# Two convolutions of a four-layer network laid out by column parity and four rows, with a normalise on GpSimd and a moved ScalarE step

## The chip, the cores and the metric

The kernel runs on 1 core of one Trainium2 chip, in one launch. The metric is the device time of that launch in microseconds (us).

## The reference

Input `x` is fp32 [32, 16, 256, 256] (samples, channels, height, width). Four residual layers follow, each with a group normalisation `gn` (8 groups) in front:

```
x = x + conv0(gn(x))     # 3x3, zero padding; weights mixed per sample: softmax over 4 experts
x = x + conv1(gn(x))     # 3x3, circular: fft2, product with the kernel's spectrum, inverse
x = x + conv2(gn(x))     # rfftn, 3x3 complex convolution over the spectrum, bias, irfftn
x = x + conv3(gn(x))     # activations quantised with one scale, int8 weights, bias
```

The expert weights of `conv0` come from the sample's pooled mean through two small products, a relu and a softmax. `conv1` is computed here as a direct convolution with wrap-around. The layers are run one after the other over all 32 samples, through the DRAM tensors `x1`, `x2` and `x3`.

## The kernel before, in words

**Layout.** A sample has 16 channels of 256x256. The 128 partitions hold (channel, row within a block of R=8 rows); the free dimension holds NB=32 blocks of W=256 columns. A quad is CB=4 blocks, so a sample has 8 quads (NQ) of [128, 1024] elements. One PSUM bank takes two blocks, 512 columns, so a quad fills two banks.

**The two fp16 convolutions** (`convolution`, names c_...; circular for the second). A 3x3 convolution is a sum of products with 128x128 banded weights `wt`, one for each of three column shifts; the taps that reach the block above or below come from `hp`, a copy of each block's outermost rows. fp32 accuracy comes from splitting x and the weights in a high and a low fp16 part: high x high, high x low and low x high. In `conv` (L516) a bank takes 9 matmuls of 512 (or 510) columns from `xp` and then 3 (L524) from `hp`, whose partitions hold high, low and high parts side by side so that one matmul does all three products. In the second convolution `row_sums` (L460) also adds up each quad's rows into `c_psu` for the next layer's edge terms, 12 matmuls of 256 columns with 64-column weights, in pairs that write the lower and the upper half of the partitions; once per sample `carry` (L481) makes six small fp32 products of those sums.

Every engine runs its own hand-written order of quads, held together by semaphores. ScalarE (`high`, L604) writes the high part; DVE (`low`) writes the normalised fp32 tile `xf` (L738, first convolution; in the second ScalarE writes it, L603) and then the low part (L742); SP copies four halo DMAs per quad (L367), ScalarE's queue two more (`upper_halos`); PE follows; DVE (`results`, four quads behind) adds x and leaves PSUM (L760), and takes statistics (L766); ScalarE's queue stores (L620). In the first convolution ScalarE also sums the next sample's input (L572, L573).

**Weights of the first convolution.** For each sample, at quad 2 of DVE's order, `mix_experts` forms `acc` [128, 768] (L721, then three L724), ScalarE rounds it to fp16 (L563), and GpSimd (POOL) writes the low parts with L424 and L428. PE's first bank of the sample waits for the latter.

**The frequency layer** (names fl_...) runs 16 steps of two blocks per sample. ScalarE's order in a step is: `high` (L1199), `normalise` of the step two ahead (L1243, which waits for a load), `spectra` (L1204), `mixed` (L1211), the store. GpSimd folds (L1283) and makes a low part (L1289); SP issues the transposing DMA (L1079) and two loads (L1073); PE does the transform (L1109, 24 matmuls with 64-column weights in pairs), the mixing (L1124, 48 matmuls, half of 128 and half of 64 columns) and the inverse (L1139, L1143). The transform of a step waits until DVE (L1316) has emptied the one PSUM buffer of the step before. Three of the 16 steps carry an edge product each, for which ScalarE waits.

**The quantised convolution** (names qc_...) does 6 bf16 matmuls per bank (L1593, L1597).

## Time and profile before

| | us |
|---|---|
| median of 3 runs | 6747.09 (6745.23 to 6748.85) |
| the profiled execution | 6749.51 |
| its span on the core | 6747.7 |
| PE busy | 6135.5 (91%) |
| DVE busy | 5123.9 (76%) |
| ACT busy | 3628.9 (54%) |
| POOL busy | 1528.0 (23%) |

The span is the time from the first to the last instruction in one profiled execution; 1.8 us lie around it. Engines: PE is TensorE, DVE VectorE, ACT ScalarE, POOL GpSimd. The four layers follow one another, so each engine's share is an average over four stages that have different limits: the stages have to be read apart. In a timeline row the first number is the start and the second the length from the first instruction's start to the last one's end; matmuls overlap, so the time that a group of them costs is the distance from its start to the start of the next.

### The profile page before, as it was taken

The numbers are of one execution on the slowest core, as the hardware profiler recorded it, in microseconds if no ns is written. First come the engines' busy times: TensorE is split into PE (matmuls) and PEld (weight loads), VectorE is DVE, ScalarE is ACT, GpSimd is POOL, SyncE is SP. The second block draws the span as 40 slices with busy tenths as digits, with TensorE's granted clock in tenths as the row PEclk, the third lists the DMA queues.
The fourth block names the chain that finished last, engine by engine and source line by source line (L and its number), as shares of the span: only waits on it lengthen the run. The fifth ranks groups of instructions, "written<-read, shape, count | busy, mean of one in ns | idle before, by whom it ended". The sixth has DMA issues, their size and how long they took to land. (4 is left out here: it accounts for less than half of the span.)

```text
span 6747.7 us, 181498 instructions
## 1 busy us (share of the span) xinstructions
PE 6135.5 (91%) x63602; PEld 3846.9 (57%) x63602; DVE 5123.9 (76%) x8004; ACT 3628.9 (54%) x5338; POOL 1528.0 (23%) x1692
## 2 busy tenths in 40 slices
PE   5999999996999999999089999999999999969998
PEld 2444444442444444444078888888888888833333
DVE  5999899995666666655768777787878788878888
ACT  5666666643444444443145555555555555558888
POOL 2000000001000000000345555455555555500000
PEclk9999999998999999999589999999999999989999
DMA  5666666654666666664067777787777787879999
GB/s 176 222 215 219 222 217 214 221 187 156 204 201 198 202 203 198 200 201 164 2 153 167 160 160 161 159 166 156 168 158 163 159 169 164 170 251 369 371 371 347
DMA packets 1011933, 1342.99 MB, mean 199 GB/s; under 512 B 652781, under 2 KB 658159, under 8 KB 1010927
## 3 DMA queue, kind: packets, MB, share of 16 engines
q1 hardware_dynamic: 861806, 897.60, 49.7%
q10 hardware_dynamic: 149504, 437.14, 20.0%
q8 instruction: 385, 6.31, 0.4%
q14 instruction: 238, 1.94, 0.1%
HBM read 543.31 MB, written 536.87 MB: 160 GB/s over the span
## 5 line engine op out<-in xcount | busy, mean ns | idle before, releaser
L516 PE MATMUL c_ps<-c_xp,c_wt 128*128 128x512 f16 (+1 forms) x9216 | 2182.1, 382 | 143.6 <-DMA c_hp<-c_xp 74.0
L516 PEld LDWEIGHTS c_ps<-c_xp,c_wt 128*128 128x128 f16 x9216 | 894.1, 98 | 1241.3 <-issue 184.0
L1124 PE MATMUL fl_pm<-mix,fl_z 128*128 128x128 f16 (+1 forms) x24576 | 1150.0, 207 | 2.0 <-issue 2.0
L1124 PEld LDWEIGHTS fl_pm<-mix,fl_z 128*128 128x128 f16 x24576 | 1094.8, 99 | 59.2 <-issue 15.9
L760 DVE SCALAR_TENSOR_TENSOR c_ys<-c_ps,c_xs 128x512 f32<-128x512 f32 x1024 | 684.2, 686 | 536.0 <-PE c_ps L524 535.1
L524 PE MATMUL c_ps<-c_hp,c_wt 96*128 96x512 f16 (+1 forms) x3072 | 843.3, 383 | 0.0
L1139 PE MATMUL fl_pi<-fl_idft,fl_yt 128*128 128x256 f16 x6144 | 813.5, 273 | 0.0
L1289 POOL TENSOR_TENSOR fl_xp<-fl_sd,fl_xp 128x512 f16<-128x512 f32 x512 | 594.7, 1162 | 912.9 <-ACT fl_xp L1199 912.0
L1283 POOL TENSOR_TENSOR fl_sd<-fl_xn 128x256 f32<-128x256 f32 x1024 | 724.6, 729 | 302.6 <-ACT fl_xn L1243 232.1
L742 DVE TENSOR_TENSOR c_xp<-c_xf,c_xp 128x1024 f16<-128x1024 f32 x512 | 624.7, 1220 | 181.8 <-ACT c_xp L606 131.9
L766 DVE BATCH_NORM_STATS2 c_stats<-c_ys 128x6 f32<-128x512 f32 x1024 | 653.4, 680 | 0.0
L603 ACT ACTIVATE c_xf<-c_xs,par 128x1024 f32<-128x1024 f32 x256 | 317.8, 1241 | 532.0 <-DVE c_ys L760 249.4
L1139 PEld LDWEIGHTS fl_pi<-fl_idft,fl_yt 128*128 128x128 f16 x6144 | 566.7, 98 | 59.1 <-DVE fl_yt L1316 0.2
L1243 ACT ACTIVATE fl_xn<-fl_xs,pars 128x512 f32<-128x512 f32 x512 | 413.9, 809 | 296.1 <-DMA fl_xs<-x 282.9
L1211 ACT ACTIVATE fl_yt<-fl_pm 128x512 f16<-128x512 f32 x512 | 304.8, 595 | 465.8 <-PE fl_pm L1124 465.2
L1109 PE MATMUL fl_pd<-fl_dft,fl_xt 128*64 128x129 f16 x12288 | 452.9, 223 | 93.4 <-DVE fl_z L1316 46.7
L1316 DVE SCALAR_TENSOR_TENSOR fl_z<-fl_pd,fl_z 128x516 f16<-128x516 f32 x512 | 353.9, 691 | 212.6 <-ACT fl_z L1204 194.3
L1316 DVE SCALAR_TENSOR_TENSOR fl_yt<-fl_pm,fl_yt 128x512 f16<-128x512 f32 x512 | 353.1, 690 | 204.9 <-ACT fl_yt L1211 200.4
L1593 PE MATMUL qc_ps<-qc_xq,base3h 128*128 128x510 bf16 (+1 forms) x1536 | 418.8, 382 | 91.6 <-DMA qc_hq<-qc_xq 74.7
L1199 ACT ACTIVATE fl_xp<-fl_sd 128x512 f16<-128x512 f32 x512 | 321.4, 628 | 316.7 <-issue 163.8
L1109 PEld LDWEIGHTS fl_pd<-fl_dft,fl_xt 128*64 128x64 f16 x12288 | 370.1, 110 | 208.7 <-issue 160.2
L524 PEld LDWEIGHTS c_ps<-c_hp,c_wt 96*128 96x128 f16 x3072 | 280.4, 98 | 362.6 <-issue 60.7
(169 smaller groups left out, 7395.1 us busy)
## 6 DMA issues: line engine op xcount, KB each, us to landing
x<-c_ys ACTq DMA_DIRECT2D x512, 512.0 KB, 3.9
c_xs<-in_x SPq DMA_DIRECT2D x256, 512.0 KB, 4.2
c_xs<-x SPq DMA_DIRECT2D x256, 512.0 KB, 4.1
fl_xs<-x SPq DMA_DIRECT2D x1024, 128.0 KB, 3.0
x<-fl_ys ACTq DMA_DIRECT2D x512, 256.0 KB, 3.9
qc_xs<-x SPq DMA_DIRECT2D x256, 512.0 KB, 5.5
out<-qc_ys SPq DMA_DIRECT2D x256, 512.0 KB, 4.6
c_hp<-c_xp SPq DMA_DIRECT2D x1024, 32.5 KB, 2.4
```

The source lines that it names most:

```text
L516: nc.tensor.matmul(ps[i % BANKS][:, :, to], wt[:, we, w, :], xp[:, d, slot, 2 * j:2 * j + 2, frm], start=s == 1 and n == 0, stop=False)
L524: last = nc.tensor.matmul(ps[i % BANKS][:, :, to], wt[0:96, we, 3 + s, :], hp[0:96, e, at:at + 2, frm], start=False, stop=s == 2)
L742: last = nc.vector.tensor_tensor(xp[:, 1, slot, :, data], xf[:, k % 2], xp[:, 0, slot, :, data], ALU.subtract)
L760: nc.vector.scalar_tensor_tensor(out=out, in0=ps[(2 * k + j) % BANKS][:], scalar=1.0 / (XSCALE * WSCALE), in1=xs[:, x_slot(e, q), 2 * j:2 ...
L766: nc.vector.bn_stats(stats[:, e, 2 * p + j, :], ys[:, slot, 2 * j:2 * j + 2, :]).then_inc(stats_done, 1)
L1109: last = nc.tensor.matmul(ps_d[64 * ri:64 * ri + 64, b, NK * h:NK * h + NK], xt[:, k % 2, d, b, ri, 64 * h:64 * h + 64], dft16[:, w, ri, : ...
L1124: last = nc.tensor.matmul(bank[:, i0:i1, h, :], z[:, k % 2, d, b, h, shift:shift + 128], mix[:, w, g, 64 * c0:64 * c1], start=shift == 1 a ...
L1139: nc.tensor.matmul(to, yt[:, k % 2, d, b, i, :], idft16[:, w, i, :], start=i == 0 and n == 0, stop=False)
L1283: last = nc.gpsimd.tensor_tensor(sd[:, k % 2, :, f], xn[:, k % 2, :, 0:128], xn[:, k % 2, :, 255:127:-1], op)
L1289: nc.gpsimd.tensor_tensor(xp[:, k % 2, 1], sd[:, k % 2], xp[:, k % 2, 0], ALU.subtract).then_inc(x_low, 1)
L1316: return nc.vector.scalar_tensor_tensor(out=parts[1], in0=src, scalar=scale, in1=parts[0], op0=ALU.mult, op1=ALU.subtract)
L1593: nc.tensor.matmul(to_ps[:, :, to], wq[:, 0, s, :], xq[:, q, 2 * j:2 * j + 2, frm], start=s == 1, stop=False)
```

## The change

Both fp16 convolutions get another layout; the other layers follow it where they read or write it.

- **Layout.** Partitions now hold (column parity, channel, row within a block of 4 rows). A sample is 64 blocks of 128 columns; a quad is 8 such blocks, still [128, 1024], and a bank takes 4 blocks, still 512 columns. `by_blocks` builds the weights. Of the three column shifts, two out of three inputs of a column are in the same position (`here`); the third is one position before (for even output columns) or behind (for odd ones).
- **Matmuls of a bank.** Three full matmuls at `here`; three pairs with 64-column weights, one writing partitions 0 to 63 from `before`, the other 64 to 127 from `behind`; from `hp` (now 128 partitions) two full ones and two pairs. That is 5 full and 10 half-width ones, all of 512 columns, where there were 12 full ones. `row_sums` becomes 24 full matmuls of 128 columns per quad (its table grows from [128, 4096] to [128, 16384] fp16); `carry` goes from six products to four.
- **Weights.** `acc` shrinks from 768 to 512 columns, and GpSimd makes the low part in one instruction instead of two.
- **The fp32 normalise** of the first convolution moves from DVE to GpSimd, quad by quad, with the low weights placed after quad 3 and the inverse deviation after quad 7.
- **Halos.** Four DMAs of 32 partitions per quad, all on SP; ScalarE's two go. The second convolution's store becomes two DMAs of 64 partitions with runs of 512 bytes, and the frequency layer's loads get runs of 1 KB instead of 2 KB.
- **Frequency layer.** ScalarE's `normalise` goes behind `spectra` and `mixed`.
- **Quantised convolution.** Columns come by parity, so a bank takes 10 matmuls with as many columns in all as the 6 before.

```diff
@@ -279,13 +278,14 @@
     XS, XP = (NQ + 1, NQ + 1) if circular else (TWO, NQ)
     FREE = 2 * PAIRS
     OUT = 2 * PAIRS
-    PITCH, DATA = (W + 4, 2) if circular else (W, 0)
+    NB, CB, W, BANK = 64, 8, 128, 4
+    PITCH, DATA = W + 4, 2
     POS, LAST = NB + 2, LAG + 6
-    columns = [(slice(0, W), slice(1 + s, 1 + s + W)) for s in range(3)] if circular else \
-        [(slice(1, W), slice(0, W - 1)), (slice(0, W), slice(0, W)), (slice(0, W - 1), slice(1, W))]
+    ONCE = 32 if circular else 16
+    here, before, behind = [slice(DATA + s, DATA + s + W) for s in (0, -1, 1)]
     n_const, n_clear = (5, 2) if circular else (5, 3)
     order = [(i + 1) % NQ for i in range(NQ)] if circular else list(range(NQ))
-    n_halo = [9 if circular and q in (0, NQ - 1) else 6 for q in range(NQ)]
+    n_halo = [6 if circular and q in (0, NQ - 1) else 4 for q in range(NQ)]
...
-        def copy_halo(dma, e, q, side, first, n, to, j):
-
-            at, part = 32 * j + 16 * side, j % 2
-            dma.dma_start(hp[at:at + 16, e, to:to + n].rearrange("p b w -> p (b w)"),
-                          xp[slice(0 if side else R - 1, 128, R), part, p_slot(e, q), first:first + n]
+        def copy_halo(dma, e, q, side, first, n, to, part):
+
+            at = 64 * part + 32 * side
+            dma.dma_start(hp[at:at + 32, e, to:to + n].rearrange("p b w -> p (b w)"),
+                          xp[slice(0 if side else 3, 128, 4), part, p_slot(e, q), first:first + n]
                           .rearrange("p b w -> p (b w)")).then_inc(halo_done[q], 16)
...
             def low_weights(t, e):
...
-                nc.gpsimd.tensor_tensor(wt[:, e, 6:9].rearrange("p s m -> p (s m)"), acc[:, 0:384],
-                                        wt[:, e, 0:3].rearrange("p s m -> p (s m)"), ALU.subtract).then_inc(w_low, 1)
-                hold(pool, w_low, t + 1, gate)
-                halo_low = wt[64:96, e, 3:6].rearrange("p s m -> p (s m)")
-                nc.gpsimd.tensor_tensor(halo_low, acc[64:96, 384:768], halo_low, ALU.subtract).then_inc(weights, 1)
+                nc.gpsimd.tensor_tensor(wt[:, e, 1].rearrange("p s m -> p (s m)"), acc[:],
+                                        wt[:, e, 0].rearrange("p s m -> p (s m)"), ALU.subtract).then_inc(weights, 1)
 
             def inverse_deviation(t):
...
+                def normalise(u, k):
+                    e, q = k // NQ, k % NQ
+                    if q == 0:
+                        hold(pool, params, u * 2 + e + 1, gate)
+                    hold(pool, loaded[x_slot(e, q)], (u + 1) * 16, gate)
+                    hold(pool, x_low, u * TWO + k + 1, gate)
+                    nc.gpsimd.tensor_scalar(xf[:, k % 2], xs[:, x_slot(e, q)], cur[:, e, 0:1], cur[:, e, 1:2],
+                                            ALU.mult, ALU.add).then_inc(normed, 1)
+
+                def pool_step(u, k, first, last):
+                    t = u * 2 + k // NQ
+                    normalise(u, k)
+                    if k % NQ == 3 and not (isinstance(t, int) and t == 0):
+                        low_weights(t, k // NQ)
+                    if k % NQ == 7 and more(t):
+                        inverse_deviation(t + 1)
+
+                body = steps(pool_step, 0, TWO, lambda u: None)
...
             def row_sums(e, p):
 
-                for pair in range(2):
+                for b in range(CB):
                     for n, (w, d) in enumerate(((0, 0), (0, 1), (1, 0))):
-                        for half in range(2):
-                            b = 2 * pair + half
-                            last = nc.tensor.matmul(ps_sum[e][64 * half:64 * half + 64, 0:W],
-                                                    rowf[:, CB * order[p] + b, w, :],
-                                                    xp[:, d, p_slot(e, order[p]), b, DATA:DATA + W],
-                                                    start=p == 0 and pair == 0 and n == 0,
-                                                    stop=p == NQ - 1 and pair == 1 and n == 2, skip_group_check=True)
+                        last = nc.tensor.matmul(ps_sum[e][:, 0:W], rowf[:, CB * order[p] + b, w, :],
+                                                xp[:, d, p_slot(e, order[p]), b, here],
+                                                start=p == 0 and b == 0 and n == 0,
+                                                stop=p == NQ - 1 and b == CB - 1 and n == 2, skip_group_check=True)
                 if p == NQ - 1:
                     last.then_inc(summed, 1)
...
@@ -510,19 +522,25 @@
                 for j in range(2):
                     i = 2 * p + j
                     pe.wait_ge(evac, t * PAIRS + i + 1 + OUT - BANKS)
-                    for s in (1, 0, 2):
-                        to, frm = columns[s]
-                        for n, (w, d) in enumerate(((s, 0), (s, 1), (6 + s, 0))):
-                            nc.tensor.matmul(ps[i % BANKS][:, :, to], wt[:, we, w, :],
-                                             xp[:, d, slot, 2 * j:2 * j + 2, frm],
-                                             start=s == 1 and n == 0, stop=False)
+                    bank, blocks = ps[i % BANKS], slice(BANK * j, BANK * j + BANK)
+                    at = CB * q + BANK * j + 1
+                    for w, d in ((0, 0), (0, 1), (1, 0)):
+                        nc.tensor.matmul(bank[:], wt[:, we, w, 0, :], xp[:, d, slot, blocks, here],
+                                         start=w == 0 and d == 0, stop=False)
+                    for w, d in ((0, 0), (0, 1), (1, 0)):
+                        for half, column in enumerate((before, behind)):
+                            nc.tensor.matmul(bank[64 * half:64 * half + 64], wt[:, we, w, 1, 64 * half:64 * half + 64],
+                                             xp[:, d, slot, blocks, column], start=False, stop=False)
                     if circular and j == 1:
                         row_sums(e, p)
-                    at = CB * q + 2 * j + 1
-                    for s in (1, 0, 2):
-                        to, frm = columns[s]
-                        last = nc.tensor.matmul(ps[i % BANKS][:, :, to], wt[0:96, we, 3 + s, :],
-                                                hp[0:96, e, at:at + 2, frm], start=False, stop=s == 2)
+                    for w in range(2):
+                        nc.tensor.matmul(bank[:], wt[:, we, w, 2, :], hp[:, e, at:at + BANK, here],
+                                         start=False, stop=False)
+                    for w in range(2):
+                        for half, column in enumerate((before, behind)):
+                            last = nc.tensor.matmul(bank[64 * half:64 * half + 64],
+                                                    wt[:, we, w, 3, 64 * half:64 * half + 64],
+                                                    hp[:, e, at:at + BANK, column], start=False, stop=w == 1)
                     last.then_inc(conv_done, 1)
...
             def store(u, k):
                 slot, at = k % SLOTS, u * TWO + k
                 q = order[k % NQ]
                 act.wait_ge(evac, at * 2 + 2 + OUT)
-                act.dma_start(y[u * 2 + k // NQ, :, CB * q:CB * q + CB, :], ys[:, slot]).then_inc(stored[slot], 16)
+                t, blocks = u * 2 + k // NQ, slice(CB * q, CB * q + CB)
+                if circular:
+                    for parity in range(2):
+                        act.dma_start(y[t, :, blocks, parity], ys[64 * parity:64 * parity + 64, slot]
+                                      ).then_inc(stored[slot], 16)
+                else:
+                    act.dma_start(y[t, :, blocks], ys[:, slot]).then_inc(stored[slot], 16)
...
                 if not circular:
-                    t = u * 2 + e
-                    if q == 0:
-                        dve.wait_ge(params, t + 1)
-                    dve.wait_ge(loaded[x_slot(e, q)], (u + 1) * 16)
-                    dve.wait_ge(x_low, u * TWO + k + 1)
-                    nc.vector.tensor_scalar(xf[:, k % 2], xs[:, x_slot(e, q)], cur[:, e, 0:1], cur[:, e, 1:2],
-                                            ALU.mult, ALU.add).then_inc(normed, 1)
                     dve.wait_ge(normed, u * TWO + k + 1)
                 dve.wait_ge(x_high, u * TWO + k + 1 + 2)
                 last = nc.vector.tensor_tensor(xp[:, 1, slot, :, data], xf[:, k % 2], xp[:, 0, slot, :, data],
                                                ALU.subtract)
...
             def step(u, k, first, last):
                 edge_part(u, k, first, last, 0)
                 stage(each(high), u, k, 0, first, N)
+                stage(each(spectra), u, k, 2, first, N)
+                edge_part(u, k, first, last, 1)
+                stage(each(mixed), u, k, 3, first, N)
+                edge_part(u, k, first, last, 2)
                 if k + 2 < N:
                     each(normalise)(u, k + 2)
                 elif not last:
                     each(normalise)(u + 1, k + 2 - N)
-                stage(each(spectra), u, k, 2, first, N)
-                edge_part(u, k, first, last, 1)
-                stage(each(mixed), u, k, 3, first, N)
-                edge_part(u, k, first, last, 2)
                 stage(each(store), u, k, 5, first, N)
...
-    columns = [(slice(1, W), slice(0, W - 1)), (slice(0, W), slice(0, W)), (slice(0, W - 1), slice(1, W))]
+    E = W // 2
+    columns = [(1, slice(0, W), slice(0, W)), (0, slice(E, W), slice(0, E)), (0, slice(1, E), slice(E, W - 1)),
+               (2, slice(0, E), slice(E, W)), (2, slice(E, W - 1), slice(1, E))]
...
 def network(nc, a, t, out):
 
-    shape = (T, 128, NB, W)
-    x1 = nc.dram_tensor("x1", shape, F32, kind="Internal").ap()
-    x2 = nc.dram_tensor("x2", shape, F32, kind="Internal").ap()
+    shape, split = (T, 128, NB, W), (T, 128, 2 * NB, W // 2)
+    x1 = nc.dram_tensor("x1", split, F32, kind="Internal").ap()
+    x2 = nc.dram_tensor("x2", (T, 64, 2 * NB, 2, W // 2), F32, kind="Internal").ap()
     x3 = nc.dram_tensor("x3", shape, F32, kind="Internal").ap()
```

PE, one quad of the second convolution, in the stretch before its loop (L528 and L532 are the new full and half-width matmuls from `xp`, L537 and L541 those from `hp`, L473 the row sums). Before:

```order
L516 MATMUL c_ps<-c_xp,c_wt 128x512 x9
L524 MATMUL c_ps<-c_hp,c_wt 128x512 x3
L516 MATMUL c_ps<-c_xp,c_wt 128x512 x9
L460 MATMUL c_psu<-c_xp,c_rowf 64x256 x12
L524 MATMUL c_ps<-c_hp,c_wt 128x512 x3
```

and now:

```order
L528 MATMUL c_ps<-c_xp,c_wt 128x512 x3
L532 MATMUL c_ps<-c_xp,c_wt 64x512 x6
L537 MATMUL c_ps<-c_hp,c_wt 128x512 x2
L541 MATMUL c_ps<-c_hp,c_wt 64x512 x4
L528 MATMUL c_ps<-c_xp,c_wt 128x512 x3
L532 MATMUL c_ps<-c_xp,c_wt 64x512 x6
L473 MATMUL c_psu<-c_xp,c_rowf 128x128 x24
L537 MATMUL c_ps<-c_hp,c_wt 128x512 x2
L541 MATMUL c_ps<-c_hp,c_wt 64x512 x4
```

The nine full matmuls have become three full ones and six half-width ones, the three from `hp` two and four, and the row sums are full-width; full and half-width groups take turns.

ScalarE, a step of the frequency layer at its start, before (L1199 high, L1243 normalise, L1204 spectra, L1211 mixed):

```order
L1199 ACTIVATE fl_xp<-fl_sd 128x512
L157 ISA
L1243 ISA
L1243 ACTIVATE fl_xn<-fl_xs,pars 128x512
L1202 REGISTER_ALU
L1203 REGISTER_ALU
L1204 ACTIVATE fl_z<-fl_pd 128x4x129
L1209 REGISTER_ALU
L1210 REGISTER_ALU
L1211 ACTIVATE fl_yt<-fl_pm 128x512
```

and now (L1217 high, L1222 spectra, L1229 mixed, L1261 normalise):

```order
L1217 ACTIVATE fl_xp<-fl_sd 128x512
L1220 REGISTER_ALU
L1221 REGISTER_ALU
L1222 ACTIVATE fl_z<-fl_pd 128x4x129
L1227 REGISTER_ALU
L1228 REGISTER_ALU
L1229 ACTIVATE fl_yt<-fl_pm 128x512
L156 ISA
L1261 ISA
L1261 ACTIVATE fl_xn<-fl_xs,pars 128x512
```

The normalise has moved from the second to the last place of the step.

POOL, in the loop of the first convolution, before (L424, L428 low weights; L432, L434 inverse deviation):

```order
L432 TENSOR_SCALAR c_root<-c_var 128x1
L157 REGISTER_ALU
L434 TENSOR_TENSOR c_inv_std<-c_root 128x1
L424 TENSOR_TENSOR c_wt<-c_acc,c_wt 128x384
L428 TENSOR_TENSOR c_wt<-c_acc,c_wt 32x384
```

and now (L447 the normalise of a quad, L425 the low weights):

```order
L447 TENSOR_SCALAR c_xf<-c_xs,c_cur 128x1024
L156 REGISTER_ALU
L447 TENSOR_SCALAR c_xf<-c_xs,c_cur 128x1024
L156 REGISTER_ALU
L447 TENSOR_SCALAR c_xf<-c_xs,c_cur 128x1024
L425 TENSOR_TENSOR c_wt<-c_acc,c_wt 128x512
L156 REGISTER_ALU
L447 TENSOR_SCALAR c_xf<-c_xs,c_cur 128x1024
L156 REGISTER_ALU
L447 TENSOR_SCALAR c_xf<-c_xs,c_cur 128x1024
```

The low weights now stand in a queue of normalises, behind quad 3 and ahead of quad 4.

## Rows read from the trace of the kernel before

**Rows 1.** Windows, one per stage: length; PE, PEld, DVE, ACT, POOL busy; PEclk; DMA; GB/s
```profile
75.00:1531.00 1456.00, 1384.48 (x6330) 614.94 (x6330) 1309.62 (x2056) 875.92 (x1353) 81.07 (x124) 0.99 0.66 214
1591.00:3192.00 1601.00, 1600.74 (x9565) 766.49 (x9566) 969.22 (x1587) 696.06 (x849) 0.00 (x0) 1.00 0.61 198
3398.00:5918.00 2520.00, 2426.34 (x44514) 2166.80 (x44515) 2002.73 (x3217) 1308.40 (x2259) 1310.31 (x1528) 0.99 0.78 162
5990.00:6747.00 757.00, 684.71 (x3006) 276.59 (x3004) 627.08 (x745) 650.39 (x748) 0.00 (x0) 1.00 0.99 365
```

**Rows 2.** Timeline, PE, first convolution, end of one sample and start of the next
```profile
798.91 2.11 PE L516 MATMUL c_ps<-c_xp,c_wt 128*128 128x512 f16 x9
...
804.15 2.93 PE L516 MATMUL c_ps<-c_xp,c_wt 128*128 128x512 f16 x9 [2.48 <-POOL c_wt L428]
...
808.16 2.39 PE L516 MATMUL c_ps<-c_xp,c_wt 128*128 128x512 f16 x9
```

**Rows 3.** Waits, 300:1500 (us in total, times, longest)
```profile
PE c_ps L516 <- POOL c_wt L428: 61.6, 27, 3.3
```

**Rows 4.** Groups of instructions by form, 300:1500, DVE and POOL
```profile
L742 DVE TENSOR_TENSOR c_xp<-c_xf,c_xp 128x1024 f16<-128x1024 f32 x211 | 258.6, 1226 | 26.6 <-DVE c_xf L738 3.0
...
L738 DVE TENSOR_SCALAR c_xf<-c_xs,c_cur 128x1024 f32<-128x1024 f32 x211 | 182.5, 865 | 5.0 <-issue 4.9
...
L724 DVE SCALAR_TENSOR_TENSOR c_acc<-c_taps,c_att,c_acc 128x768 f32<-128x768 f32 x78 | 79.5, 1019 | 2.7
...
L721 DVE TENSOR_SCALAR c_acc<-c_taps,c_att 128x768 f32<-128x768 f32 x26 | 16.1, 620 | 0.9
...
L424 POOL TENSOR_TENSOR c_wt<-c_acc,c_wt 128x384 f16<-128x384 f32 x27 | 24.7, 914 | 553.1 <-ACT c_wt L563 553.1
L428 POOL TENSOR_TENSOR c_wt<-c_acc,c_wt 32x384 f16<-32x384 f32 x27 | 24.5, 906 | 4.8 <-POOL c_wt L424 4.8
```

**Rows 5.** Timeline, PE, second convolution, one quad and a half
```profile
2400.26 2.12 PE L516 MATMUL c_ps<-c_xp,c_wt 128*128 128x512 f16 x9
2402.21 0.82 PE L524 MATMUL c_ps<-c_hp,c_wt 96*128 96x512 f16 x3
2402.87 2.12 PE L516 MATMUL c_ps<-c_xp,c_wt 128*128 128x512 f16 x9
2404.92 0.85 PE L460 MATMUL c_psu<-c_xp,c_rowf 128*64 128x256 f16 x12
2405.70 0.83 PE L524 MATMUL c_ps<-c_hp,c_wt 96*128 96x512 f16 x3
2406.36 0.38 PE L516 MATMUL c_ps<-c_xp,c_wt 128*128 128x512 f16 x1
```

**Rows 6.** Timeline, PE, frequency layer, one step
```profile
4404.35 0.88 PE L1109 MATMUL fl_pd<-fl_dft,fl_xt 128*64 128x129 f16 x24
4405.15 2.22 PE L1124 MATMUL fl_pm<-mix,fl_z 128*128 128x128 f16 x48
```

**Rows 7.** Groups by form, PE, 1800:3000 (24 samples)
```profile
L481 PE MATMUL c_psm<-c_moved,c_projected 128*128 128x48 f32 x192 | 29.3, 275 | 0.0
```

**Rows 8.** The page, costliest groups: the transform, and the low part on POOL
```profile
L1289 POOL TENSOR_TENSOR fl_xp<-fl_sd,fl_xp 128x512 f16<-128x512 f32 x512 | 594.7, 1162 | 912.9 <-ACT fl_xp L1199 912.0
...
L1109 PE MATMUL fl_pd<-fl_dft,fl_xt 128*64 128x129 f16 x12288 | 452.9, 223 | 93.4 <-DVE fl_z L1316 46.7
```

**Rows 9.** Timeline, PE, frequency layer, behind the step with the edge products
```profile
4226.40 0.88 PE L1109 MATMUL fl_pd<-fl_dft,fl_xt 128*64 128x129 f16 x24 [0.75 <-DVE fl_z L1316]
```

**Rows 10.** DMA queues, 3800:5800: packets, MB, share of 16 engines
```profile
q1 hardware_dynamic: 493237, 212.85, 57.1%
```

**Rows 11.** DMA queues, 1800:3000
```profile
q1 hardware_dynamic: 55246, 127.03, 34.7%
q10 hardware_dynamic: 41396, 113.64, 26.8%
```

**Rows 12.** Groups by form, DVE, 1540:1560, while POOL clears two tiles
```profile
L789 DVE TENSOR_SCALAR c_acc<-c_taps 128x768 f32<-128x768 f32 x1 | 8.6, 8640 | 7.2 <-DMA c_spread<-in_k1s 7.2
```

161 lines of the change are left out of this document (89 added, 72 removed).

## Prediction

> **What bounds the kernel now.** The windows come first, one per stage, because the shares of the page are a mean over four stages [rows 1]. The reader should see PE busy for 1384.48 of 1456.00 us in the first convolution, for all of 1601 us in the second, and for 2426.34 of 2520 us in the frequency layer, each at a granted clock of 0.99 or 1.00. So three stages go by PE, and in the first there are 71.5 us in which it idles. In the quantised convolution DMA is busy at 0.99 and moves 365 GB/s: it goes by its transfers.
>
> The timeline of PE then gives the price of each group as the distance from its start to the next start. Nine full matmuls of 512 columns take 2402.21 − 2400.26 = 1.95 us, 0.217 each, and a quad of the second convolution 2406.36 − 2400.26 = 6.10 us [rows 5]. In the first, a sample's first bank starts late: 2.48 us of idle time stand before it, and it lasts 4.01 us to the next instead of about 2.60 [rows 2]. The waits say who it was: PE behind POOL's low weights, 61.6 us in 27 samples, 2.28 each [rows 3].
>
> **The switch between full and half-width matmuls.** The change makes PE alternate, so this price matters most. A quad of before holds 24 full matmuls, six pairs of half-width ones of 256 columns, and one way there and back. The twelve half-width ones last 0.85 us from first start to last end, less than twelve times 0.109 = 1.30, so the two of a pair run beside each other and a pair costs 0.109 [rows 5]. Then 6.10 − 24 × 0.2174 − 6 × 0.109 = **0.228 us** is left for one round trip. Nearly half of it is seen on the way in: L516's nine matmuls last 2404.92 − 2402.87 = 2.05 us when half-width ones follow, 0.10 more than otherwise. The frequency layer agrees: 12 pairs of 129 columns should take 0.66 and take 0.80, 0.14 for one side [rows 6]; twice that, 0.28, is my upper bound. The lower bound is zero, should streams of 512 columns hide it, which no row shows. I take 0.228, since this is the same kernel's code on the same kind of tile.
>
> The Trainium skill, TensorEngine Tiling (Array Packing), Key Properties, says that changing the tiling mode drains the engine; the row agrees in kind. The same page credits narrow tiles with up to twice the throughput: by that alone a bank would fall from 12 to 10 full matmuls' time, 2.17 us, and each convolution would gain. That reading is rival B.
>
> **First convolution.** A bank now has five full matmuls and five pairs of 512 columns, ten times 0.2163 (the 2.60 of before over 12), and two round trips: 2.163 + 0.456 = 2.62 against 2.60. Times 16 banks × 32 samples: **+9 us**.
>
> The wait for the weights should go. On DVE the chain ahead of it loses the normalise (L738, 865 ns) and a third of the three L724 (1019 ns each, 768 columns, now 512) and of L721, together about 1.2; POOL's two instructions (914 + 906 ns) become one of 128x512, which a like one in the frequency layer does in 1.16 [rows 4, 8]. That is 0.87 + 1.2 + 0.66 = 2.7 us earlier, against 2.28 needed. What comes back is the idle time, 71.5 / 32 = 2.23 per sample, and the lower clock behind it: at 0.99 over the stage 0.45 per sample. 31 changes of sample × 2.7 = **−84 us**. Upper bound of the gain: a sample that shows more, as the one in rows 2 (2.48 idle and 1.4 in its first bank); lower bound: none, rival C.
>
> The normalise on POOL must take under 45.5 / 8 = 5.7 us per quad. POOL's two-input subtraction of 512 columns takes 1162 ns [rows 8] and DVE's normalise of 1024 takes 865 [rows 4], so I bound it by 0.9 and 2.3 us: hidden, and costed at nothing. Its cover is PE's lag of several quads; if DVE had to wait for it instead, see D. SP's four halo DMAs for the former six instructions of two queues are hidden as well (DMA share 0.66).
>
> **Second convolution.** A bank costs 10 × 0.2174 + 0.456 = 2.63. The row sums are full-width now, 24 × 128 columns, at a quarter of 0.2174 plus a nanosecond or two: 24 × 0.056 = 1.34 against 6 × 0.109 + 0.228 = 0.88. They stand between a half-width and a full group, so they add no switch. Quad: 2 × 2.63 + 1.34 = 6.60, +0.50 on 6.10. Times 256 quads: **+128 us**. A sample's six carry products become four: 192 of them are busy 29.3 us in 24 samples [rows 7], each some 0.2 on the path, −0.4 × 32 = **−13 us**. DMA goes from one store of 4 KB runs per quad to 512-byte runs. Now the stores' queue (q10) has 41396 packets in 1200 us [rows 11]; there will be many more: rival E. Nothing in the sum, as DMA stands at 0.61 [rows 1].
>
> At the stage's start the table of row sums grows from 1 to 4 MB, and DVE's first instructions run beside a POOL clear (L789, 8640 ns where its like takes 620 [rows 4, 12]). PE waits there for taps and constants: **+2 us**, 0 to 8.
>
> **Frequency layer.** PE idles 93.4 us in front of the transform L1109, half of it put down to DVE's L1316 [rows 8]. Once per sample, behind the step with an edge product, 0.75 us stand there [rows 9], 32 × 0.75 = 24 us in all: ScalarE's normalise stands ahead of `spectra` in its queue, and `spectra` ahead of DVE's emptying. Put last, the normalise delays neither, and its own user is two steps away. **−20 us.** Bounds: −93 if the whole idle time goes, and +15 if the normalise becomes late in its turn. Loads with 1 KB runs add 128 packets a step; this queue moved 493237 packets in 2000 us at 57.1% of 16 engines, 0.037 us each [rows 10], so 0.3 us more of an engine's share per step of 4.92, hidden.
>
> **Sum.** +9 − 84 + 128 − 13 + 2 − 20 = +22 on the profiled 6749.5, which lies 2.4 above the median: 6769 against the median. The carry and clock terms lean to more gain than I took (rows 2), so I write **6765**.
>
> **Rivals.**
> B, *the switch is cheaper with streams of 512 columns.* Against: 0.10 on the way in stands behind full streams of 512 already. For: only streams of 129 and 256 were half-width. There are 2 × 1024 round trips, 467 us of my sum. A quarter cheaper gives 6648; half, 6532; free, 6298. It turns "slower" into "faster" from 4% off. Chance 0.18, half of that up to a quarter cheaper.
> F, *the moved normalise takes back all idle time in the frequency layer:* 93 instead of 20, so 6692. The 93.4 us have several releasers, so 0.08.
> C, *the weights stay late.* POOL's low weights stand behind the normalise of quad 3 (up to 2.3 us), which stands behind DVE's low part of two quads earlier. If that eats the 2.7 us that the chain gained, the −84 go: 6849. For: ScalarE still rounds `acc` at the same place, and normalise 4, on which DVE's low part waits, stands behind the low weights. Chance 0.11.
> D, *POOL holds up DVE.* DVE needs 1309.62 / 32 = 40.9 us per sample, and 32.8 after its normalise and the smaller mix are gone. If every normalise blocked it, at 2.3 us it would need 32.8 + 18.4 = 51.2 against PE's 42.8: 6765 + 32 × 8.4 = 7034. It decides from 1.25 us per quad. That the two hinder each other is seen in 8640 for 620 ns [rows 12]. Against: the low part of quad k − 2 releases the normalise of k, so it starts while DVE reads PSUM. The Trainium skill, SBUF — State Buffer, on the shared port pair, says that a GpSimd instruction and a DVE one with two SBUF inputs lock each other out for their whole length; only L742 is of that kind in a quad. Chance 0.06.
> E, *short stores make the second convolution go by DMA.* A quad's store becomes 1024 packets of 512 bytes. Between 0.037 us per packet (rows 10) and 26.8% × 16 × 1200 / 41396 = 0.124 (rows 11) lies the point from which it decides: DMA is busy 0.61 × 6.10 = 3.7 us per quad; at the 365 GB/s of rows 1 the 512 KB of the store take 1.4 of it, so (6.6 − 2.3) × 16 / 1024 = 0.067. At 0.080 the quad takes 2.3 + 5.1 = 7.4 us, 0.8 more than PE: 6765 + 256 × 0.8 = 6970. Short packets in rows 10 are nearer, so 0.05.
>
> **How the numbers follow.** A run of this kernel tells 0.2%, 13.5 us, from no change. My forecast has 0.52: about 40 us either way for the switch (0.23 to 0.28 gives +53), the wait and the frequency layer; of it 0.12 falls below −0.2%, 0.14 within, 0.26 above. B 0.18 and F 0.08 are faster; C 0.11, D 0.06 and E 0.05 slower. So faster 0.38, same 0.14, slower 0.48. The range from 6640 to 6850 holds my forecast, F, C, and B up to a quarter; it leaves out D, E and the rest of B, 0.20.
>
> **What the changed profile would show.** Right: banks of 2.62 us from start to start in both convolutions, the quad of the second at 6.6, L473 at 1.3; no wait on POOL before a sample's first bank; the first stage some 75 us shorter and the second some 115 longer; less idle time before the transform. Wrong: banks near 2.2 to 2.4 (B); PE idle in the first convolution behind POOL's L425 (C) or DVE's L742 behind L447 (D); in the second, PE idle with DMA near 1 (E). The forecast is wrong in sign if the round trip costs less than about 0.22 us.

## The result and the profile after

The change makes the kernel slower: 6867.38 us (median of 4 runs, 6856.76 to 6874.85) against 6747.97 us, a ratio of 1.0175 with a 95% interval of 1.0157 to 1.0192. The forecast was 6765, in a range of 6640 to 6850: slower, as the likeliest case said, but by 119 us and not 18, and above the range.

By stage, from its first to its last matmul in the two profiled executions:

| stage | before, us | after, us | difference | forecast |
|---|---|---|---|---|
| first convolution | 1453.8 | 1375.2 | −78.6 | −75 |
| up to the second | 62.5 | 66.6 | +4.1 | +2 |
| second convolution | 1607.9 | 1832.7 | **+224.8** | +115 |
| up to the frequency layer | 186.3 | 189.4 | +3.1 | 0 |
| frequency layer | 2536.5 | 2499.5 | −37.0 | −20 |
| quantised convolution | 769.6 | 776.8 | +7.2 | 0 |

Nearly all of the miss lies in one row. The windows of the changed kernel over the first three stages, to be read beside [rows 1] (same columns):

```profile
74.60:1449.70 1375.10, 1375.10 (x7864) 387.72 (x7866) 1096.23 (x1801) 852.68 (x1352) 359.78 (x344) 1.00 0.71 240
1516.30:3349.00 1832.70, 1771.02 (x14080) 748.93 (x14080) 973.01 (x1592) 692.74 (x848) 0.00 (x0) 0.97 0.64 184
3542.70:6037.80 2495.10, 2426.92 (x44575) 2165.33 (x44576) 2004.53 (x3222) 1313.75 (x2270) 1300.66 (x1536) 0.99 0.82 164
```

The first convolution has no idle PE any more and a full clock. The second, which had neither idle time nor a lower clock before, now has 61.7 us of idle PE, and a granted clock of 0.97: 3% of 1832.7 is another 55 us. Together that is 117, somewhat more than the missing 110, since idle time that falls into a slow stretch is counted in both.

The loss is not in the quads. The timeline of PE shows one, and then the place at which PE's loop of two samples turns:

```profile
2406.87 1.52 PE L473 MATMUL c_psu<-c_xp,c_rowf 128*128 128x128 f16 x24
2408.23 0.59 PE L537 MATMUL c_ps<-c_hp,c_wt 128*128 128x512 f16 x2
2408.76 0.63 PE L541 MATMUL c_ps<-c_hp,c_wt 128*64 128x512 f16 x4
2409.32 0.82 PE L528 MATMUL c_ps<-c_xp,c_wt 128*128 128x512 f16 x3
2410.07 0.85 PE L532 MATMUL c_ps<-c_xp,c_wt 128*64 128x512 f16 x6
2410.85 0.61 PE L537 MATMUL c_ps<-c_hp,c_wt 128*128 128x512 f16 x2
2411.39 0.63 PE L541 MATMUL c_ps<-c_hp,c_wt 128*64 128x512 f16 x4
2411.95 0.82 PE L528 MATMUL c_ps<-c_xp,c_wt 128*128 128x512 f16 x3
2412.70 0.85 PE L532 MATMUL c_ps<-c_xp,c_wt 128*64 128x512 f16 x6
2413.48 1.52 PE L473 MATMUL c_psu<-c_xp,c_rowf 128*128 128x128 f16 x24
```

```profile
2125.36 0.39 PE L494 MATMUL c_psm<-c_side_taps,c_projected 128*128 128x48 f32 x2
2129.28 1.46 PE L528 MATMUL c_ps<-c_xp,c_wt 128*128 128x512 f16 x3 [3.54 <-issue]
2130.67 1.06 PE L532 MATMUL c_ps<-c_xp,c_wt 128*64 128x512 f16 x3
2133.16 1.06 PE L532 MATMUL c_ps<-c_xp,c_wt 128*64 128x512 f16 x3 [1.42 <-issue]
```

A quad takes 2413.48 − 2406.87 = 6.61 us (forecast 6.60), and a bank 2411.95 − 2409.32 = 2.63 (2.62). But at the turn PE stands still for 3.54 and then 1.42 us with nothing to wait for ("issue"), and three full matmuls take 1.39 us between starts where they take 0.75. The granted clock says the same. In this stretch it stands at 0.50, which is 1.2 of 2.4 GHz, and it does so for 6.8 to 10.2 us at each of the loop's 14 jumps back:

```profile
2126.94:2137.18 10.24, 6.47 (x18) 1.24 (x18) 2.04 (x3) 5.27 (x6) 0.00 (x0) 0.50 0.45 133
```

A turn takes about 115 us where its quads and carry products add up to about 108.

What it may have waited for is in the last row of the DMA queues, the one that carries instructions. In the stretch from 1800 to 3000 us the kernel before has no such row; the changed one has (the first row here is the stores', for rival E):

```profile
q10 hardware_dynamic: 176701, 87.75, 26.6%
q8 instruction: 100, 1.64, 0.6%
```

100 blocks of 16 KB of *instructions*, 9 or 10 in each turn. Counted between two branch records of PE's sequencer, a turn has 1264 instructions before and 1822 to 1830 after: each matmul is two (with its weight load), and the row sums alone went from 12 matmuls a quad to 24. The Trainium skill, Runtime: NRT & Kernel Launch, Instruction fetch mechanics, gives TensorE an instruction memory of 2048 instructions filled in blocks of 256, and says that a taken branch to a target outside the current window of two pages must wait for a fetch. The trace agrees in kind, but not in the size of that window: the loop of 1264 instructions, nearly five blocks, runs with no load at all.

### The profile page after: what moved, and what is told of

Its sections match the earlier page's. It is cut to its first block and busy times, and to the rows that moved or that the text cites. A ratio compares the mean times of both kernels' runs of the same rounds, so it can differ in the third digit from the quotient of the medians.

```text
span 6870.7 us, 197720 instructions
## 1 busy us (share of the span) xinstructions
PE 6289.2 (92%) x71666; PEld 3793.3 (55%) x71666; DVE 4918.3 (72%) x7755; ACT 3605.4 (52%) x5338; POOL 1796.0 (26%) x1915
## 5 line engine op out<-in xcount | busy, mean ns | idle before, releaser
L528 PE MATMUL c_ps<-c_xp,c_wt 128*128 128x512 f16 x3072 | 853.9, 387 | 118.5 <-DMA c_hp<-c_xp 78.0
L532 PE MATMUL c_ps<-c_xp,c_wt 128*64 128x512 f16 x6144 | 890.1, 395 | 18.6 <-issue 18.6
L752 DVE TENSOR_TENSOR c_xp<-c_xf,c_xp 128x1024 f16<-128x1024 f32 x512 | 650.3, 1270 | 120.4 <-ACT c_xp L624 93.3
L1229 ACT ACTIVATE fl_yt<-fl_pm 128x512 f16<-128x512 f32 x512 | 305.4, 596 | 739.7 <-PE fl_pm L1142 739.7
L541 PE MATMUL c_ps<-c_hp,c_wt 128*64 128x512 f16 x4096 | 651.2, 398 | 0.0
L537 PE MATMUL c_ps<-c_hp,c_wt 128*128 128x512 f16 x2048 | 624.6, 386 | 0.0
L532 PEld LDWEIGHTS c_ps<-c_xp,c_wt 128*64 128x64 f16 x6144 | 262.2, 109 | 580.8 <-issue 474.5
L528 PEld LDWEIGHTS c_ps<-c_xp,c_wt 128*128 128x128 f16 x3072 | 221.7, 99 | 635.3 <-issue 502.5
L1005 POOL TENSOR_TENSOR mix<-fw_total,mix 128x1536 f32 x16 | 51.6, 3223 | 1977.8 <-ACT mix L996 1977.8
L1127 PE MATMUL fl_pd<-fl_dft,fl_xt 128*64 128x129 f16 x12288 | 451.2, 223 | 66.5 <-DMA fl_xt<-fl_xp 36.0
L1612 PE MATMUL qc_ps<-qc_xq,base3h 128*128 128x256 bf16 (+2 forms) x2560 | 422.8, 296 | 92.7 <-DMA qc_hq<-qc_xq 78.8
```

What stands on the lines that cost most here:

```text
L528: nc.tensor.matmul(bank[:], wt[:, we, w, 0, :], xp[:, d, slot, blocks, here], start=w == 0 and d == 0, stop=False)
L532: nc.tensor.matmul(bank[64 * half:64 * half + 64], wt[:, we, w, 1, 64 * half:64 * half + 64], xp[:, d, slot, blocks, column], start=False, ...
L537: nc.tensor.matmul(bank[:], wt[:, we, w, 2, :], hp[:, e, at:at + BANK, here], start=False, stop=False)
L541: last = nc.tensor.matmul(bank[64 * half:64 * half + 64], wt[:, we, w, 3, 64 * half:64 * half + 64], hp[:, e, at:at + BANK, column], start ...
L752: last = nc.vector.tensor_tensor(xp[:, 1, slot, :, data], xf[:, k % 2], xp[:, 0, slot, :, data], ALU.subtract)
L1127: last = nc.tensor.matmul(ps_d[64 * ri:64 * ri + 64, b, NK * h:NK * h + NK], xt[:, k % 2, d, b, ri, 64 * h:64 * h + 64], dft16[:, w, ri, : ...
```

## The experiments

Two theories stood for the 110 us. **The loop's size:** the loop has outgrown the instruction memory, so each turn loads it again and waits behind the jump. **The layout:** the new row sums, halos or carry products stall PE at that place. In the diffs below, "..." and the ends of some calls stand for lines that are left out.

**All nine matmuls of the kernel before cut in two.** The layout and the columns stay the same, and there are more instructions (1840 a turn):

```diff
-                            nc.tensor.matmul(ps[i % BANKS][:, :, to], wt[:, we, w, :],
-                                             xp[:, d, slot, 2 * j:2 * j + 2, frm],
-                                             start=s == 1 and n == 0, stop=False)
+                            for b, nb in ((0, 1), (1, 1)) if circular else ((0, 2),):
+                                nc.tensor.matmul(ps[i % BANKS][:, b:b + nb, to], wt[:, we, w, :],
+                                                 xp[:, d, slot, 2 * j + b:2 * j + b + nb, frm],
+                                                 start=s == 1 and n == 0 and b == 0, stop=False)
```

> The kernel before, with each of the nine full matmuls from c_xp in the second convolution cut in two of 256 columns: the same columns, the same layout, but PE's loop of two samples grows from about 1270 instructions to about 1840, as many as the changed kernel has (about 1830). Theory (the loop no longer fits the instruction memory and is loaded again in every turn): quads stay near 6.1 to 6.2 us, and each of 15 turns shows a stall of some 7 us behind the loop's edge, +110 us in all (6850 to 6880), with instruction blocks loaded all through the stage. Rival (the stalls come from the new layout, its row sums or its halos): no stall, no loads, within 20 us of the kernel before.

Measured: 6814.08 us, ratio to the kernel before 1.0091 (1.0075 to 1.0108). The second convolution takes 1680.4 us, +72.5, with loads all through the stage and a stall at each turn:

```profile
q8 instruction: 103, 1.69, 0.6%
```

```profile
2150.71 0.61 PE L481 MATMUL c_psm<-c_moved,c_projected 128*128 128x48 f32 x4
2153.32 2.16 PE L517 MATMUL c_ps<-c_xp,c_wt 128*128 128x256 f16 x18 [2.00 <-issue]
```

The theory of the layout falls: the old layout does it too. My size was off, +63 and not +110 us: each jump back has one stall of 2.0 to 2.7 us, and behind 11 of the 14 the clock is at 0.50 for only 3.4 us, so it is some 4 us a turn, not 7.

**Fewer cuts, to find the limit.** Six, seven and eight of the nine matmuls cut: 1648, 1712 and 1776 instructions a turn.

```diff
+                            for b, nb in ((0, 1), (1, 1)) if circular and s != 2 else ((0, 2),):
...
+                            for b, nb in ((0, 1), (1, 1)) if circular and (s, n) not in ((2, 2), (2, 1)) else ((0, 2),):
...
+                            for b, nb in ((0, 1), (1, 1)) if circular and (s, n) != (2, 2) else ((0, 2),):
```

> As the run with all nine matmuls cut in two, but with six of the nine: PE's loop of the second convolution has about 1650 instructions, between the 1270 that are not loaded again and the 1830 that are. If the room is over 1650: no instruction block is loaded within the stage, no stall at the loop's edge, only the few ns that each cut costs (6765 to 6775). If it is smaller: loads all through, 2.5 us per turn more (6800).

> As the runs that cut matmuls of the kernel before in two, with seven of the nine: PE's loop of the second convolution has 1712 instructions. 1648 gave no load within the stage, 1826 and 1840 gave 9 to 10 per turn. No load if the room is eight blocks of 256 with one always kept for the block ahead (1792); loads if it is less.

> With eight of the nine: 1776 instructions. If the loop may take up 1792 wherever it begins: no load. If what counts is how many blocks of 256 it touches, and it begins inside one: loads in every turn and 2.5 us of stall, about +40 us on the run with seven.

| instructions a turn | second convolution, us | blocks loaded, 1800 to 3000 us | kernel, us | ratio to before |
|---|---|---|---|---|
| 1648 | 1620.2 | none | 6767.25 | 1.0018 (1.0008 to 1.0027) |
| 1712 | 1622.3 | none | 6752.34 | 0.9996 (0.9987 to 1.0006) |
| 1776 | 1677.5 | 104 | 6827.83 | 1.0107 (1.0090 to 1.0123) |
| 1840 | 1680.4 | 103 | 6814.08 | 1.0091 (1.0075 to 1.0108) |

64 more instructions cost 2 and 3 us in two of the steps and 55 us in the third, between 1712 and 1776. The cuts themselves cost 12 to 14 us of the stage. Whether the limit is a number of instructions or of blocks touched (where the loop begins in one was not varied) stays open.

**The loop written out.** The changed kernel without the jump:

```diff
-            with pe.Fori(0, T // 2 - 1) as u:
-                body(u, False)
+            if circular:
+                for u in range(T // 2 - 1):
+                    body(u, False)
+            else:
+                with pe.Fori(0, T // 2 - 1) as u:
+                    body(u, False)
```

> The changed kernel with PE's loop of the second convolution written out in full, nothing else. Theory (what costs is the jump back to instructions that are no longer there): instructions are still loaded, in sequence and ahead of use, and the 7 us per turn go: about -105 us, 6760. Rival 1 (loading itself is too slow for PE): no gain. Rival 2 (the stalls have to do with the work at that place, the carry product): no gain either, and the stalls stay in the same place of every second sample.

Measured: 6755.56 us, 1.0008 of the kernel before (0.9998 to 1.0017): 112 us gained, 107 of them in this stage. The second convolution takes 1726.0 us, PE has no wait in it from 1800 to 3000 us, and its instructions are loaded all the same in that stretch:

```profile
q8 instruction: 78, 1.28, 0.4%
```

So here loading costs nothing that shows while it runs ahead in sequence; the jump back is what costs. 1726.0 − 1607.9 = +118 is also the measure of the forecast for this stage, 115.

**The loop made short.** The changed kernel's row sums without their two low products:

```diff
-                    for n, (w, d) in enumerate(((0, 0), (0, 1), (1, 0))):
+                    for n, (w, d) in enumerate(((0, 0),)):
...
-                                                stop=p == NQ - 1 and b == CB - 1 and n == 2, skip_group_check=True)
+                                                stop=p == NQ - 1 and b == CB - 1 and n == 0, skip_group_check=True)
```

> The changed kernel with only the high x high product of the row sums (8 matmuls a quad instead of 24; the two low products are left out). PE's loop shrinks to about 1310 instructions. By PE's work alone -16 x 0.056 x 256 = -230 us. Theory: the stalls behind the loop's edge go too, -340 us in all (6530), and no instruction block is loaded within the stage. Rival: -230 us (6640), stalls still there.

Measured: 6522.05 us, 345 less than the changed kernel; 1312 to 1316 instructions a turn. The second convolution takes 1499.1 us, 333.6 less, of which the missing matmuls explain 230 by the estimate above and 227 as measured against the loop written out (1726.0 − 1499.1); two blocks are loaded from 1800 to 3000 us instead of 100. This bears the same theory out from the other side.

**ScalarE's normalise, alone and undone.** In the kernel before it is moved last, in the changed one back to the second place:

```diff
                 stage(each(high), u, k, 0, first, N)
-                if k + 2 < N:
-                    each(normalise)(u, k + 2)
-                elif not last:
-                    each(normalise)(u + 1, k + 2 - N)
...
                 stage(each(mixed), u, k, 3, first, N)
                 edge_part(u, k, first, last, 2)
+                if k + 2 < N:
+                    each(normalise)(u, k + 2)
+                elif not last:
+                    each(normalise)(u + 1, k + 2 - N)
```

> The kernel before with ScalarE's normalise last in the frequency layer's step, nothing else. If this part alone explains that stage's 37 us: 6705 to 6715, the stage 2495 instead of 2532 us, and no wait behind the step with the edge product. If the new loads of x (1 KB runs) or the order of partitions had a share: only 20 to 25 us of it (6722 to 6727).

> The changed kernel with ScalarE's normalise in the frequency layer back in the second place. The stage took 2530 to 2537 us in two kernels with the old order and loads, 2479 with the new order alone, and 2487 to 2500 in seven kernels with the new order and the new loads of x (1 KB runs). If the loads cost some 14 us whatever the order: the stage about 2545, the kernel 6910 to 6920. If the order is worth 37 with the new loads: about 2530, 6900 to 6905.

Measured: 6704.0 us, 0.9930 of before (0.9914 to 0.9947), and 6914.31 us, 47 more than the changed kernel. The transform's group in the pages of these two, the moved one first, to be read beside [rows 8] (93.4 us idle before) and the changed kernel's 66.5:

```profile
L1109 PE MATMUL fl_pd<-fl_dft,fl_xt 128*64 128x129 f16 x12288 | 451.1, 222 | 48.5 <-issue 23.5
```

```profile
L1127 PE MATMUL fl_pd<-fl_dft,fl_xt 128*64 128x129 f16 x12288 | 451.8, 223 | 97.7 <-DVE fl_z L1334 45.2
```

The wait for DVE's `fl_z` comes and goes with the order, either way worth 47 us of the kernel. What the loads with 1 KB runs cost is not settled. With the old order nothing shows: the stage takes 2533.0 us with the new loads and 2523 to 2549 in five profiled kernels with the old ones. With the new order the one kernel with the old loads takes 2479, and nine with the new loads take 2487 to 2502. The kernel's 6914 also lies where I expected it if the loads cost some 14 us, and the stage's 2533 where I expected it if they cost nothing.

**The fp32 normalise back on DVE**, in the changed kernel:

```diff
-                    nc.gpsimd.tensor_scalar(xf[:, k % 2], xs[:, x_slot(e, q)], cur[:, e, 0:1], cur[:, e, 1:2],
-                                            ALU.mult, ALU.add).then_inc(normed, 1)
...
                     t = u * 2 + k // NQ
-                    normalise(u, k)
...
+                    if q == 0:
+                        dve.wait_ge(params, u * 2 + e + 1)
+                    dve.wait_ge(loaded[x_slot(e, q)], (u + 1) * 16)
+                    dve.wait_ge(x_low, u * TWO + k + 1)
+                    nc.vector.tensor_scalar(xf[:, k % 2], xs[:, x_slot(e, q)], cur[:, e, 0:1], cur[:, e, 1:2],
+                                            ALU.mult, ALU.add).then_inc(normed, 1)
```

> The changed kernel with the first convolution's fp32 normalise back on DVE. DVE then has some 37 + 8 x 0.85 = 43 to 44 us of work per sample of 43 us of PE. Theory (the move to GpSimd took part in the 79 us that this stage gained): a wait before some samples' first bank returns and DVE comes close to the bound: 20 to 60 us slower than the changed kernel. Rival (the smaller mix and the single low part already made the weights early enough): within 10 us of it.

Measured: 6884.22 us, 17 more than the changed kernel; the first convolution 1391.3 instead of 1375.2. From 300 to 1400 us PE waits for the weights 8.1 us in all, and DVE is busy 1007 of 1100 us:

```profile
PE c_ps L524 <- POOL c_wt L425: 8.1, 10, 1.3
```

So of the 79 us that this stage gained, the move to GpSimd has about 16. Some 63 remain for the rest of the new layout, with the smaller mix and the single low part, and these were not taken apart. The 17 us lie between the two expectations: neither was right alone.

**The switch.** In three kernels: all full matmuls of a bank in one group and all half-width ones in another; then also every second bank beginning with its half-width ones; then that with the loop written out:

```diff
-                    for w, d in ((0, 0), (0, 1), (1, 0)):
-                        for half, column in enumerate((before, behind)):
...
                     if circular and j == 1:
                         row_sums(e, p)
                     for w in range(2):
                         nc.tensor.matmul(bank[:], wt[:, we, w, 2, :], hp[:, e, at:at + BANK, here],
+                    for w, d in ((0, 0), (0, 1), (1, 0)):
+                        for half, column in enumerate((before, behind)):
...
+                    if j == 0:
+                        full(True)
+                        last = halves(False)
+                    else:
+                        halves(True)
+                        last = full(False)
```

> The changed kernel with a bank's full matmuls (3, the row sums, 2) in one group and its half-width pairs (3 + 2) in another: the same matmuls, one round trip between full and half-width per bank instead of two. Theory (0.228 us per round trip): banks of 2.40 instead of 2.63 us, -0.228 x 1024 = -233 us: about 6635, if DVE and DMA keep up. Rival (the time of a bank is the half-width pairs' own, not the switches'): no change.

> As the run with groups, and every second bank begins with its half-width pairs, so that one round trip serves two banks: banks of 2.28 us on average, another -0.114 x 1024 = -117 us: about 6520 for PE alone. Above that by as much as DVE (37 us or more per sample of the first convolution, against PE's 37.5) or the transfers (half-width first needs both halos' and neighbours' columns no earlier) set the end.

> The last one with PE's loop of the second convolution written out in full: -105 us more, about 6415, if the cause of the stalls is the jump back and DVE does not bind; then the fastest version so far, faster than the kernel before by some 330 us.

Measured: 6652.83 us (0.9862, 0.9840 to 0.9883), 6615.94 us (0.9802, 0.9786 to 0.9819) and 6523.01 us (0.9670, 0.9654 to 0.9686). The timeline of PE in the grouped kernel:

```profile
2402.20 0.82 PE L528 MATMUL c_ps<-c_xp,c_wt 128*128 128x512 f16 x3
2402.86 0.59 PE L533 MATMUL c_ps<-c_hp,c_wt 128*128 128x512 f16 x2
2403.38 0.85 PE L537 MATMUL c_ps<-c_xp,c_wt 128*64 128x512 f16 x6
2404.06 0.61 PE L541 MATMUL c_ps<-c_hp,c_wt 128*64 128x512 f16 x4
2404.60 0.82 PE L528 MATMUL c_ps<-c_xp,c_wt 128*128 128x512 f16 x3
```

A bank is now 2.40 us instead of 2.63 for the same matmuls: 0.23 for the round trip that went, as taken from [rows 5]. With the loop written out, alternating banks make the second convolution 1549.7 instead of 1726.0, which is 1.5 round trips in each of 512 banks, 0.2295 each. The kernels still came out above the expected 6635, 6520 and 6415. In the last one the second convolution is as short as 0.228 us per round trip makes it, and the miss lies in the first. That gave back less, 1310.5 us in the grouped kernel and 1322.8 in the last instead of 1375.2, where 1.5 round trips per bank would have made some 1200: with shorter banks PE waits for the low weights again.

```profile
PE c_ps L528 <- POOL c_wt L425: 35.3, 22, 2.6
```

```profile
PE c_ps L530 <- POOL c_wt L425: 53.9, 24, 3.7
```

The first row is of the grouped kernel, the second of the last one, both from 300 to 1300 us.

**The weights earlier.** Each step of that chain one quad earlier on its engine; and then with PE's small products at banks 5, 8 and 9:

```diff
-                        if i == 6:
+                        if i == 4:
                             group_means(t + 1)
-                        elif i == 8:
+                        elif i == 6:
                             hidden_product(t + 1)
...
-                if attending and k % NQ == 2:
+                if attending and k % NQ == 1:
                     mix_experts(t)
```

> The fastest version so far (one switch per bank, loop written out), with the chain of the first convolution's weights one quad earlier on every engine (pooled product, hidden layer, logits, mix, high and low weights). There PE waited for the low weights 53.9 us in 24 samples, 2.2 each, and ran at a clock of 0.98. Theory: that wait goes and the clock stays up, -70 to -100 us, about 6440. Rival (DVE, 830 of 1000 us busy, or something else is late by as much): less than 20 us.

> As the run with the weights' chain one quad earlier, with PE's small products one or two banks later than there (banks 5, 8, 9 instead of 4, 6, 8): there PE waited 61.8 us in 23 samples for DVE's wide sums and 17.5 for the totals. Theory: both waits go and the low weights are still in time, the first convolution 1260 to 1290 us instead of 1378 (early) and 1323 (not early), the kernel 6460 to 6490. Rival: the low weights are late again, 1320 or more.

Both missed: 6578.72 and 6572.33 us, 56 and 49 more than without them. The waits of PE from 300 to 1300 us, of the first and of the second:

```profile
PE c_psc L504 <- DVE c_wide L742: 61.8, 23, 2.8
PE c_psc L500 <- DVE c_total L723: 17.5, 21, 1.5
PE c_ps L530 <- DVE c_ys L790: 12.8, 11, 2.2
```

```profile
PE c_ps L530 <- DVE c_ys L790: 101.2, 64, 3.8
```

The wait for the weights went, and another took its place each time: PE stood for the inputs of its own small products, and, when those came later, for DVE to empty PSUM. In the second kernel DVE itself stood 69.8 us in 24 samples for the totals of ScalarE, which may be why it was late. Moving the steps one quad along did not help here; what would shorten the chain was not tried.

**The frequency layer's loop written out as well**, on the first of these two:

```diff
-            with pe.Fori(0, T // LOT - 1) as u:
+            for u in range(T // LOT - 1):
                 body(u, False)
```

> The last one with PE's loop of the frequency layer written out too. This loop of four samples has over 10000 instructions, and blocks are loaded all through the stage anyway; what goes is the jump back, seven times. Theory: 2.5 to 4 us per jump as in the second convolution, -20 to -30 us. Rival (the time lost around those jumps is other engines' own loops starting again, whose code is loaded as well): under 10 us.

Measured: 6567.67 us, 11 less; the stage 2482.8 instead of 2493.8. That lies between the two expectations, and it is some 5 us below the lowest of the nine kernels that agree in this stage (2487 to 2502), which differ by more among themselves: not settled.

## Why the prediction was right in sign and wrong in size

The sign was luck. What the sum counted comes to no change that stands clear of the noise: with the loop written out, and so with the one cost gone that it did not count, the kernel takes 6755.56 us, 1.0008 of the kernel before (0.9998 to 1.0017), and 9 us less than the forecast of 6765. "Slower" came from a cost that the forecast had at nothing.

- **Switch between full and half-width** (0.228 us a round trip): right. 0.227 to 0.230 between the changed kernel and the three of the switch, so the upper bound of 0.28 and rival B both fall. The bank was 2.63 (2.62), the quad 6.61 (6.60).
- **Second convolution, quads and carry** (+128 − 13 = +115): right for what it counted; 118 was measured once the loop was written out. The row sums take 1.36 us (1.34), and the carry products with what lies around them about 0.36 us less per sample (0.4).
- **The step that failed** is a term that the sum lacked. For every edit I counted the time of its instructions and never their number against the loop they stand in. That this stage goes by PE was right. That PE loses nothing at the loop's edge was not even written down: it was taken over from a kernel whose loop was some 450 to 510 instructions short of the limit. What the runs showed in its place is a jump back to instructions that have to be loaded again, some 7.6 us at each of 14 jumps: 107 us of the stage, 112 of the kernel. The trace of before hinted at it: no instruction block is loaded within the loops of the two convolutions, which have 846 and 1264 instructions, and 46 or 47 are in every turn of the frequency layer, whose loop has 11390. The price of the jump does not stand in it.
- **First convolution** (−84 + 9): right to 4 us, 78.6 gained. (2.60 over 12 is 0.2167, which makes the bank 0.023 us longer and the +9 a +12.) The wait for the weights is gone (rival C falls in this kernel, and comes true as soon as banks are shorter). Its parts are less sure than their sum: I gave the move of the normalise 0.87 of the 2.7 us by which the chain gets shorter, and undoing it took back only a fifth of the gain. The other parts were not tested one by one.
- **GpSimd's normalise** (0.9 to 2.3 us, hidden): 1.20 us, hidden. Rival D falls: DVE's low part takes 1330 ns on average instead of 1226 [rows 4], 0.1 us per quad, far from the 1.25 at which it decides. That average hides two kinds. From 300 to 1400 us, 51 of the 205 low parts start while a normalise is running on GpSimd; they take 1687 ns and the other 154 take 1212. A long one, with the normalise beside it:

```profile
332.17 1.19 POOL L447 TENSOR_SCALAR c_xf<-c_xs,c_cur 128x1024 f32<-128x1024 f32 x1
332.49 1.94 DVE L752 TENSOR_TENSOR c_xp<-c_xf,c_xp 128x1024 f16<-128x1024 f32 x1
```

  The low part ends 1.07 us after the normalise does, and so do all the others of this kind: DVE stands until GpSimd's instruction is over. In all 51 GpSimd had begun first, and its own instruction got no longer (1196 ns); the other order does not occur. This agrees with the rule in the Trainium skill, SBUF — State Buffer, Who interferes with whom, that the two lock each other out for a whole instruction. It costs little here because only one low part in four meets a normalise and DVE is not what the stage goes by.
- **Frequency layer** (−20, bounds −93 and +15): right in mechanism, undersized; the stage got 37.0 us shorter. The wait behind the edge product went, and others before the transform with it; alone the move is worth 47 us, which I could have read as half of the 93.4 us in [rows 8], the half put down to DVE.
- **Short stores** (rival E): 176701 packets of this queue took 26.6% of 16 engines for 1200 us, 0.029 us each, under the 0.067 at which it decides.
- **Start of the second convolution** (+2): +4. The quantised convolution's +7 and the next start's +3 I left at nothing. They were not tested; in the later kernels with the new code the quantised stage took 769 to 773 us, so at least half of the 7 is that run's own.

The range reached to 6850 for the sake of rival C. The forecast of the likeliest case carried no width for what a kernel does around its instructions, only for the costs it named.

## What to carry to other kernels

Before making a loop's body longer, count its instructions on each engine, not only their time, and look whether the instruction queue has rows in that stage: here 1712 on TensorE loaded nothing and 1776 cost 55 us in 14 jumps back. Writing the changed kernel's loop out avoids the cost, and a body 6% shorter than its 1826 should, which was tried in the old layout only. Where full and half-width matmuls take turns, put each kind in one group and let neighbouring groups meet in the same kind. The change is worth having with both: 6523 us against 6748, 3.3% faster, where as it stood it was 1.8% slower. Not all of that is the layout's: ScalarE's moved normalise brings the kernel before to 6704 us by itself, so some 180 us remain for the rest.

## What the runs showed of the hardware

- A loop on TensorE of 1712 instructions is not loaded again, and one of 1776 loads 9 blocks of 16 KB in each turn. In two kernels with loops of nearly the same size, 1840 and 1826 instructions, the stall behind the jump was 2.0 to 2.7 us in one, and 1.7 to 3.6 us, with a second one of 0.6 to 2.2 behind it, in the other. In the first the granted clock fell to 0.50 for 3.4 us behind most stalls, in the second for 6.8 to 10.2 us, over which its matmuls ran at about half their pace. Why the one stalls longer than the other was not tried.
- Straight code is loaded at no cost that shows: 78 blocks in 1200 us beside a PE that never stood still.
- A round trip between full and 64-column matmuls costs 0.23 us, with streams of 256 columns (0.228, from [rows 5]) and of 512 (0.227 to 0.230) alike.
- A subtraction on DVE with two inputs in SBUF stood until a running GpSimd instruction was over, and took 1.07 us from there, in all 51 cases from 300 to 1400 us.
